# Transformer block with routed experts: first queries spread by GpSimd, loads reordered, maxima and an end chain moved, rings of six

### Which function is being tuned?

```python
# x (4, 512, 128), c (4, 128); 16 heads of 8; 8 experts, w1 (8, 128, 512), w2 (8, 512, 128), two experts for each row
sa, ca, ga, sb, cb, gb = (silu(c) @ wmod) split in six        # ga, gb: size at least 0.25, sign kept
h = layernorm(x) * (1 + ca) + sa
q, k, v = h @ wq + bq, h @ wk + bk, h @ wv + bv               # split in 16 heads
att = softmax(causal(q k^T / sqrt(8)))
y = (att v) @ wo + bo
x = x + ga * (layernorm(y) * gamma + beta)
h = layernorm(x) * (1 + cb) + sb
logits = (h @ gate_w + gate_b) / 0.9
p = softmax of the two largest logits, 0 elsewhere
f = sum over the two experts of p_e * (gelu(h @ w1_e + b1_e) @ w2_e + b2_e)
x = x + gb * (layernorm(f) * ln_g + ln_b)
```

### Which lines change?

- The first batch's queries are copied into `qx` by GpSimd, 16 copies one after the other, in place of 16 DMAs; GpSimd clears two of the four `qx` buffers before them and two between them. The clearing of `v_pad` goes from GpSimd to VectorE.
- The biases come in by two small loads and are repeated by GpSimd copies. ScalarE issues them, `c`, `wmod` and `b1`. The loads of gamma, beta, ln_g, ln_b, the third and fourth x, and the late weights move behind the first `max_rows`. `b1` is turned in slot 3. ScalarE takes its first exponent ahead of the columns.
- `x_rows` is cleared by copies from one cleared region, issued by SyncE in the slots 0 to 11, in place of ScalarE's nine writes from the chip ahead of and among the first pieces.
- Fills and maxima of quad 1, which stood ahead of slot 0, go into its first three units, four in each; those of quad 2 into the next six, two in each.
- The third batch's end chain runs earlier in slots 14 and 15 and includes choices and places, which stood in tiles 0 to 4; the last batch's chain moves up by one tile, and its predecessor's `put_rows` from tile 5 to tile 0.
- The rings of gathered tiles and of results get six buffers each.

```diff
+    FIRST_AT = {2: 2, 4: 4, 7: 6}
+    def fills_of(g, u):
+        if g == 0:
+            return [(1, 4 * u + n) for n in range(4)] if u < 3 else [(2, 2 * u - 6 + n) for n in range(2)] if u < 9 else []
+        return [(g + 2, f) for f in FILL_AT[u]] if g + 2 < G else []
-    XG = 4
-    YR = 4
+    XG = 6
+    YR = 6
...
@@ SyncE
             load_x(0)
             sp.wait_ge(rows_set, 4)
-            sp.dma_start(rows_a[COL_C:NA, :], c).then_inc(rows_in, 16)
-            for dst, src in ((rows_a[COL_BQX:COL_BQX + 4], bq), (rows_k, bk)):
-                for r in range(3):
-                    sp.dma_start(...).then_inc(rows_in, 16)
...
-            sp.dma_start(rows_b1, ...).then_inc(rows_in, 16)
-            sp.dma_start(wmods, wmod).then_inc(mod_in, 16)
...
-            for dst, src in ((gam_all, gamma), (bet_all, beta), (lng_all, ln_g), (lnb_all, ln_b)):
-                sp.dma_start(dst[:], row(src)).then_inc(bcast_in, 16)
-            load_x(2)
...
-            def spread_first(q):
-                if q == 0:
-                    sp.wait_ge(qx_zero, RING)
-                sp.wait_ge(first_lo, 2 * q + 1)
-                for j in range(4):
-                    at = slice(HEAD * j, HEAD * (j + 1))
-                    sp.dma_start(qx[at, q, j, :].bitcast(F32), q_first[q % 2][at].bitcast(F32)).then_inc(qk_in[q], 16)
-            spread_first(0)
-            spread_first(1)
-            spread_first(2)
...
+            def clear_spare():
+                sp.wait_ge(zeros_set, 1)
+                sp.dma_start(regions[0][E].rearrange("(p r) c -> p (r c)", p=P), zeros).then_inc(zero_in[0], 16)
+            def clear(s, n):
+                sp.wait_ge(zero_in[0], 16)
+                sp.dma_start(regions[s][n], regions[0][E]).then_inc(zero_in[s], 16)
+            def load_rest():  # x of batch 2, gamma, beta, ln_g, ln_b, bo, gate_b, wo, gate_w, b2, x of batch 3
...
             max_rows(0)
+            clear_spare()
             for g in range(G):
...
+                if g == 0:
+                    load_rest()
+                if g < E:
+                    clear(0, g)
+                if 3 <= g <= 3 + E:
+                    clear(1, g - 3)
@@ GpSimd
+            for n in range(2):
+                pool.memset(qx[:, n].bitcast(F32), 0.0).then_inc(qx_zero, 1)
             inv_sqrt(x_var, vare_x, rstd_x, x_rstd, 1)
-            for n in range(2):
-                pool.memset(v_pad[:, n], 0.0).then_inc(vpad_clear, 1)
...
+            def spread_first(q):
+                pool.wait_ge(first_lo, 2 * q + 1)
+                pool.wait_ge(qx_zero, q + 1)
+                for j in range(4):
+                    if 4 * q + j > 0:
+                        pool.wait_ge(spread_set, 4 * q + j)
+                    at = slice(HEAD * j, HEAD * (j + 1))
+                    pool.tensor_copy(qx[at, q, j, :], q_first[q % 2][at].bitcast(F32)).then_inc(spread_set, 1)
+            pool.wait_ge(x_rstd, 2)
+            spread_first(0)
+            spread_first(1)
+            pool.wait_ge(spread_set, 8)
+            for n in range(2, RING):
+                pool.memset(qx[:, n].bitcast(F32), 0.0).then_inc(qx_zero, 1)
+            pool.wait_ge(qx_zero, RING)
+            spread_first(2)
+            spread_first(3)
+            pool.wait_ge(spread_set, 4 * QUADS)
+            pool.memset(zeros, 0.0).then_inc(zeros_set, 1)
@@ TensorE
             for f in range(NF):
                 fill(0, f)
-                if f == 4:
-                    first_rows(2)
-                    first_rows(3)
-                if f == 8:
+                if f in (2, 4, 7):
+                    first_rows(FIRST_AT[f])
+                    first_rows(FIRST_AT[f] + 1)
+                if f == 9:
                     project_v(0, hT_set, 1)
-            for f in range(NF):
-                fill(1, f)
...
+            max_turn(0, v_set, 1)
@@ ScalarE
             x_normalise(0)
             turned_x(0)
-            act.wait_ge(zeros_set, 1)
-            clear_first(range(0, 3))
-            for n in range(4):
+            for n in range(2 * QUADS):
                 first_piece(n)
-                if n % 2 == 1:
-                    clear_first(range(3 * (n // 2) + 3, 3 * (n // 2) + 6))
...
@@ VectorE, slots 14 and 15 (soon: the last batch's slots)
+                        if q == 3 and soon:
+                            if u == 5:
+                                choose_first(e)
+                            if u == 6:
+                                choose_second(e)
+                            if u == 7:
+                                sum_up(e)
+                                h2_rows_of(e)
+                            if u == 9:
+                                find_places(e, M[:])
@@ VectorE, tiles
                 if j in (0, 1, 2, 3):
                     divide(last, j, SIDE[j % 2])
-                    if j < 3:
-                        (choose_first, choose_second, sum_up)[j](last - 1)
-                elif j == 4:
-                    find_places(last - 1, s)
...
@@ GpSimd, tiles
-                if j == 2:
+                if j == 0:
+                    put_rows(last - 1)
+                elif j == 1:
                     xb(last)
                 elif j == 5:
-                    put_rows(last - 1)
```

More of the change, by code:

```diff
@@ L164, in build @@
         rows_m = probs[0:1, 1, 2 * T + 2 * P:2 * T + 4 * P].rearrange("o (n p) -> o n p", n=2)
-        rows_b1 = probs[0:E * FC, 1, 2 * T + 4 * P:2 * T + 5 * P]
+        raw_q, raw_k = (probs[0:4, 1, 2 * T + 4 * P + 32 * n:2 * T + 4 * P + 32 * (n + 1)] for n in range(2))
         zeros = probs[:, 1, 2 * T + 5 * P:2 * T + 5 * P + REGION // P * ROW]
@@ L169, in build @@
         wmods = late[:, 1:3].rearrange("p n t -> p (n t)")[:, 0:6 * C]
+        rows_b1 = late[0:E * FC, 2, 2 * P:3 * P]
         bias_lo = late[0:2, 3, :].bitcast(F32R)
@@ L368, in _ @@
-            spread_first(0)
-            spread_first(1)
-            spread_first(2)
-            max_rows(0)
[L372 to L379, removed]
+            regions = [rows_of.rearrange("(n r) c -> n r c", r=REGION) for rows_of in x_rows]
@@ new lines, in clear_spare @@
+            def clear_spare():
[5 more added lines that the diff above has]
+            def load_rest():
+                load_x(2)
+                for dst, src in ((gam_all, gamma), (bet_all, beta), (lng_all, ln_g), (lnb_all, ln_b)):
+                    sp.dma_start(dst[:], row(src)).then_inc(bcast_in, 16)
+                for t in range(TT):
+                    sp.dma_start(bo_raw[:, C * t:C * (t + 1)], bo.rearrange("(o n) -> o n", o=1).to_broadcast([2, C])).then_inc(bias_in, 16)
+                b2_rows = b2.rearrange("(o e) c -> o e c", o=1).to_broadcast([P, E, C])
+                for dst, src in ((gate_b_all[:], row(gate_b)), (wos[:], wo), (gws[:], gate_w),
+                                 (w1s[:].rearrange("p (e f) -> p e f", e=E)[:, :, F:WB], b2_rows)):
+                    sp.dma_start(dst, src).then_inc(late_in, 16)
+                load_x(3)
@@ L457, in _ @@
             pool.memset(wkx, 0.0).then_inc(consts_set, 1)
-            for n in range(2):
-                pool.memset(qx[:, n].bitcast(F32), 0.0).then_inc(qx_zero, 1)
+            pool.wait_ge(raw_in, 32)
+            pool.wait_ge(rows_set, 4)
+            for dst, src in ((rows_a[COL_BQX:COL_BQX + 4], raw_q), (rows_k, raw_k)):
+                pool.tensor_copy(dst.rearrange("q (j r i) -> q j r i", j=4, i=DH)[:, :, 0:3, :],
+                                 src.rearrange("q (j r i) -> q j r i", r=1, i=DH).to_broadcast([4, 4, 3, DH])).then_inc(rows_set, 1)
             pool.wait_ge(consts_set, 4)
@@ L605, in slot @@
                     if e >= 0:
+                        soon = b == B - 1
                         if q == 1 and n == 1:
                             xb(e)
-                        if q == 2 and n == 3:
-                            inv_sqrt(y_var, vare_e, rstd_e, y_rstd, e)
-                        if q == 2 and n == 4:
+                        if q == 2 and n == (2 if soon else 3):
+                            inv_sqrt(e_var, vare_e, rstd_e, e_rstd, 2 * e)
+                        if q == 2 and n == (3 if soon else 4):
                             gated(e)
                             residual(e)
-                        if q == 3 and n == 1:
-                            inv_sqrt(r_var, vare_e, rstd_e, r_rstd, e)
-                        if q == 3 and n == 4:
+                        if soon and q == 2 and n == 4 or not soon and q == 3 and n == 1:
+                            inv_sqrt(e_var, vare_e, rstd_e, e_rstd, 2 * e + 1)
+                        if q == 3 and n == 4 and not soon:
                             h2_rows_of(e)
@@ L650, in side @@
             def side(j):
-                if j == 2:
+                if j == 0:
+                    put_rows(last - 1)
+                elif j == 1:
                     xb(last)
                 elif j == 5:
-                    put_rows(last - 1)
[L655 to L658, removed]
```

(97 more changed lines are left out.)

178 lines of the change are left out of this document (81 added, 97 removed).

### Where does the old version spend its time?

One profiled execution on the slowest core, in us unless ns is written; L12 is line 12 of the kernel. 1 busy time (PEld: TensorE's weight loads), 2 busy tenths in 40 slices (PEclk: granted clock), 3 DMA queues, 4 the chain that ended last, 5 costly groups with the idle time before them and its releaser, 6 DMA issues.

```text
span 441.3 us, 8250 instructions
## 1 busy us (share of the span) xinstructions
PE 308.7 (70%) x2117; PEld 227.1 (51%) x2117; DVE 259.0 (59%) x1084; ACT 201.9 (46%) x478; POOL 207.6 (47%) x277
## 2 busy tenths in 40 slices
PE   0604567999989897798876865969588368988600
PEld 0302335766556464565553533668587267987500
DVE  4312587789667957668786513374377425668342
ACT  1210326668545764457642565433364225566331
POOL 9700005376332641565526455136556755656512
PEclk9999799999999959999968988899699869999955
DMA  2793424323369722642201000112111125222131
GB/s 81 136 279 108 168 52 150 122 56 119 116 191 317 219 96 75 192 123 98 97 1 40 14 1 24 27 32 72 54 32 50 49 68 149 64 56 74 60 95 48
DMA packets 35600, 41.97 MB, mean 95 GB/s; under 512 B 5316, under 2 KB 25075, under 8 KB 35411
## 3 DMA queue, kind: packets, MB, share of 16 engines
q1 hardware_dynamic: 31474, 26.81, 22.6%
q10 hardware_dynamic: 1584, 9.51, 5.7%
q0 software_dynamic: 2496, 5.13, 3.5%
HBM read 22.90 MB, written 21.98 MB: 102 GB/s over the span
## 4 chain that ended last, share of the span: by engine, by line
PE 36%; DVE 20%; issue 12%; SPq 9%; DMA 7%; POOL 7%; ACT 5%; DVEq 2%; POOLq 0%; ACTq 0%
PE O L789 6%; PE X L943 5%; PE S L772 5%; PE X L754 5%; DVE junk L1276 5%; PE S L955 4%; DMA qx<-probs 2%; SPq L335 2%; POOL x_rows L565 2%; DMA y_rows<-probs,put_to 2%; PE M L799 2%; DVEq L1507 1%; DVE probs L1510 1%; ACT probs L1137 1%; SPq L331 1%
## 5 line engine op out<-in xcount | busy, mean ns | idle before, releaser
L1276 DVE CUSTOM_DVE_ANT_0 junk<-X,mask 128x512 f32<-128x512 f32 (+3 forms) x256 | 113.5, 486 | 56.7 <-PE X L754 54.6
L1137 ACT ACTIVATE probs<-S 128x512 f32<-128x512 f32 x160 | 89.4, 604 | 68.2 <-PE S L772 64.3
L495 POOL TENSOR_SCALAR_AFFINE_SELECT probs<-probs 128x512 f32<-128x512 f32 (+1 forms) x80 | 43.7, 552 | 141.8 <-ACT probs L1137 141.7
L754 PE MATMUL X<-kx,qx 126*128 126x512 f32 (+3 forms) x256 | 75.4, 351 | 33.3 <-DMA qx<-probs 22.1
L772 PE MATMUL S<-qx,kx 128*128 128x512 f32 (+3 forms) x256 | 79.7, 379 | 5.1 <-ACT probs L1137 4.9
L1178 ACT ACTIVATE probs<-X,cols 128x128 f32<-128x128 f32 x184 | 52.3, 370 | 55.1 <-PE X L943 55.0
L754 PEld LDWEIGHTS X<-kx,qx 126*128 126x128 f32 x256 | 48.9, 203 | 46.8 <-issue 25.3
L943 PE MATMUL X<-probs 128*128 128x128 f32 x368 | 54.4, 294 | 24.4 <-DVE probs L1510 20.5
L632 POOL DMA_INDIRECT y_rows<-probs,put_to x46 | 45.7, 993 | 43.9 <-DVE probs L1517 36.9
L943 PEld LDWEIGHTS X<-probs 128*128 128x128 f32 x368 | 47.9, 203 | 28.4 <-DVE probs L1510 27.7
L772 PEld LDWEIGHTS S<-qx,kx 128*128 128x128 f32 x256 | 43.3, 199 | 23.8 <-issue 11.4
(11 more groups left out here) (223 smaller groups left out, 397.8 us busy)
## 6 DMA issues: line engine op xcount, KB each, us to landing
x_rows<-probs ACTq DMA_DIRECT2D x9, 516.0 KB, 8.7
x_rows<-x_rows ACTq DMA_DIRECT2D x9, 516.0 KB, 4.5
kx<-k_rows SPq DMA_DIRECT2D x12, 256.0 KB, 2.8
qx<-q_rows SPq DMA_DIRECT2D x48, 64.0 KB, 3.7
probs<-x_rows SPq DMA_DIRECT2D x46, 64.5 KB, 1.8
q_rows<-q_out SPq DMA_DIRECT2D x9, 256.0 KB, 3.0
k_rows<-k_out SPq DMA_DIRECT2D x9, 256.0 KB, 3.0
w1s<-in_L_ffn_w SPq DMA_DIRECT2D x2, 1024.0 KB, 5.6
```

The costliest lines, as they stand in the source:

```text
L495: pool.affine_select(out=v, in_=v, compare_op=ALU.is_ge, fill=0.0, base=0, pattern=pattern, channel_multiplier=-1).then_inc(masked, 1)
L754: mm = pe.matmul(X[:, f % 3, col:col + P * (tile + 1)], qx[0:MAX_ROW, r, head, tile * P:(tile + 1) * P], kx[0:MAX_ROW, r, 0:P * (tile + 1) ...
L1137: act.activation(probs[:, g % 2, u * 512:(u + 1) * 512], S[:, (NU * g + u) % 3], ACT.Exp, scale=SCALE).then_inc(exps, 1)
L1276: dve.tensor_tensor_reduce(out=junk[:, k % 2, 0:width], in0=X[:, f % 3, col:col + width], in1=mask[:, T - width:T], scale=1.0, scalar=LOWE ...
```

### What were the times without the change?

| | |
|---|---|
| time, median of 3 (lowest to highest) | 445.18 us (443.74 to 447.35) |
| profiled execution, time / span | 443.2 us / 441.3 us |
| PE busy | 308.7 us, 70% |
| VectorE busy | 259.0 us, 59% |
| ScalarE busy | 201.9 us, 46% |
| GpSimd busy | 207.6 us, 47% |
| `max_fill`, L1276, x256 | 113.5 us, mean 486 ns |
| scatter of a tile, L632, x46 | 45.7 us, mean 993 ns |
| scatter of routed rows, L565, x32 | 31.1 us, mean 971 ns |
| mean granted TensorE clock | 0.912 |

### Faster or slower?

New time over old: 0.961, so faster.

| | before | changed |
|---|---|---|
| time, median (lowest to highest) | 446.26 us (443.74 to 447.61) | 428.48 us (425.86 to 431.24) |
| ratio, 95% interval | | 0.961 (0.953 to 0.969) |
| profiled execution, time / span | 443.2 / 441.3 us | 431.24 / 429.5 us |
| mean granted TensorE clock | 0.912 | 0.881 |

17.8 us faster, where 445 to 417, so 28 us, was forecast; the time lies 0.5 us inside the upper end of the range of 406 to 429. The profiled execution of the changed kernel is its longest and that of before is shorter than the four in the table, so the two spans differ by 11.8 us only. An execution over 1.5% above the fastest of its kernel is called slow; there are two in this document, 435.75 us with the clearing writes ahead and 448.67 us with the broadcasts moved, and the ratios leave them out.

What follows compares the result with a forecast made beforehand. The prediction gave each of three touched parts its own limit: the start, slots 1 to 15 and the tiles. From 445 us it took 22 for the start, 0 for the slots and 6 for the tiles: 417 us, range 406 to 429.

Steps and rivals of the forecast that it cites:

- First fill at 19 to 20 us, 20 us won: Start: without spreading DMAs and early clearing writes, the first fill moves from 39.6 us to 19 or 20, about 20 won.
- First rows 5 to 8 us earlier, because the clearing writes no longer hold ScalarE: Start: first pieces came at 22 to 25 us behind ScalarE's clearing writes; without both delays, first rows come near 17 us.
- First exponent near 37 us: Start of slot 0: without quad 1's fills and DMA wait, 26.6 us after the first fill become about 17, 9 more won.
- VectorE would pay 7 us in slot 0: Slot 0: 32 maxima in place of 16 add 8 us of VectorE; idle time takes up a little, 7 charged.
- the net of 22 us: Start as a whole: 20 for the first fill, plus 9 for the first exponent, less 7 for slot 0.
- 9 won for 7 paid: Quad 1's fills and maxima moved into slot 0: 9 us gained before the first exponent, 7 us charged in slot 0.
- Slots 1 to 15 count 0: Slots 1 to 15: same work as before, and VectorE free for the added choices in 14 and 15; 0 us.
- a delay of the maxima in SyncE's queue: All slots, part of the strongest contrary case: copies and clears delay max_rows and loads 1.5 us per slot; 447 us, slower 0.01.
- The third batch's end chain free in slots 14 and 15, tiles 6 us shorter: Slots 14, 15 and tiles: added choices find VectorE free, 0; moved choices and places, six buffers, earlier last chain bring 6 us.

### Why the prediction came out as it did

The main cause of the outcome, 17.8 us less, is the start: the first fill of row maxima starts 21.6 us earlier (39.6 to 18.0 us) because the small loads ahead of everything come sooner and three things that made each other slower are gone: SyncE's broadcasts ahead of the DMAs that spread the first queries, ScalarE's clearing writes beside them, and the spreading DMAs themselves, in whose place GpSimd copies. Of that lead, 22.5 us at the first quad's outputs, 7.3 us were lost again at once because fourteen late loads now stand ahead of the third quad's maxima. With those loads moved behind these maxima the kernel took 423.3 us.

The time lies inside the forecast range by 0.5 us, and one of its four executions, of 431.2 us, outside. The gain forecast was 28 us: the start came as forecast, two of the terms behind it did not.

- **First fill at 19 to 20 us, 20 us won.** Right within 2 us: 18.0 us, 21.6 won. Four kernels lead from one to the other. With the broadcasts alone moved in the kernel before, the spreading DMAs were issued 9.4 us earlier and the fill came at 36.5 us, 3.1 won. With everything changed but the spreading DMAs it came at 23.6 us, 12.9 more. Of these, 5.5 us is the head of the chain, which the prediction did not have (the transposed x of batch 0 is written from 10.6 us on instead of 16.1; TensorE's first transposes had waited 8.7 us for small loads and now wait 4.6). The other 7.4 us is by this estimate the clearing writes in the DMA engines, with what else was reordered; no run took them alone out of the kernel before. GpSimd's copies brought the last 5.5 us. Once the copies do the spreading, the writes matter little: put back ahead they cost the fill 3.9 us, of which 1.7 stood ahead of the first write, so 2.2 at most.
- **First rows 5 to 8 us earlier, because the clearing writes no longer hold ScalarE.** The first rows of the keys came 8.4 us earlier (24.45 to 16.03 us), but 5.5 us of that is the head of the chain. The writes are the smaller share.
- **First exponent near 37 us.** The time was right, 36.9 us, in part by luck: the stretch from the fill took 18.8 us where about 17 were forecast, and the fill was 1 to 2 us early. The reason given, that the second quad's fills and the wait for its DMAs no longer stand ahead, holds in part. With those fills put back ahead it came at 38.9 us, so they account for 2.0 us of the 7.8 us won between first fill and first exponent; the other 5.8 came with the rest of the change, in which the waits for the second quad's spreading DMAs (3.2 us of TensorE's time) also fell away.
- **VectorE would pay 7 us in slot 0.** The size was right, 6.9 us up to the first outputs, and so the net of 22 us was met at 22.5. But TensorE was the fuller engine, 26.2 of 28.3 us busy. With these fills and maxima put back ahead of slot 0, quad 0's outputs came 3.4 us earlier: what was forecast as 9 won for 7 paid was in truth a loss up to there. That kernel took 425.9 us, which its spread does not tell from 428.5.
- **Slots 1 to 15 count 0.** This is the step that failed. From slot 3 to slot 14 it held, the lead was 15.2 us at both ends. But the broadcasts, x and late weights were counted only as gone from the start, not as placed ahead of something else. These late loads took SyncE from 56.0 to 62.4 us, the third quad's maxima waited until 66.0 us to be issued, and TensorE stood for 5.9 us, 7.3 us of the slot. With the late loads moved behind these maxima that wait was gone, one of 1.9 us came in the slot behind, and the whole kernel was 5.2 us shorter in the medians, 3.1 us between two executions at the same mean clock. The prediction had named a delay of the maxima in SyncE's queue, but as 1.5 us in every slot, as the way to a slower kernel; it came once, and large. The Trainium skill, page "DMA: Bandwidth & Descriptors", section "Queues, rings and completion order", says that descriptors of one issuing engine's ring are consumed in ring order on each DMA engine. The trace fits that and does not prove it: the maxima, issued at 66.0 us behind loads that kept the DMA engines 97% busy from 56 to 66 us, released TensorE only at 71.3 us.
- **The third batch's end chain free in slots 14 and 15, tiles 6 us shorter.** The first of these is part of the 0 that failed. VectorE had the time, but TensorE takes its work in order, and it waited 4.0 us for the normalised rows and 2.0 us for the sums of ranks with the scores behind them. From quad 13's outputs to quad 15's it took 28.5 us against 20.6 before and 22.2 with the chain put back to its old places. The part behind was 4.5 us shorter in the profiled executions, and some 10 us shorter at an equal clock of 0.87 (152.4 and 152.8 us in two kernels with the packed chain, 162.2 with it put back). With the whole chain put back the kernel took 430.2 us, so the packing is worth 1.7 us or nothing, where 0 for the slots and 6 for the tiles were forecast. The rings of six brought nothing that is to be seen, 162.2 us behind the slots with them at 0.87 and 160.7 with rings of four at 0.88; they were not tried alone.

By the trace the sum is 22.5 at the start, less 7.3 for the late loads, less 7.9 for the last slots, plus 4.5 (in the profiled executions) to 10 (at an equal clock) behind them: 12 to 17 us; measured 17.8 in the medians, forecast 28.

### What carries over to other kernels?

When a load is moved out of the way of one transfer, look for the next one that will stand behind it in the same queue, and put bulk loads behind the small transfer that an engine will need first. A chain moved to where its engines idle still stops the engine that takes its links in program order: price each link's latency on that engine, not the busy time. Several causes that hold one another, here queue order, full DMA engines and the transfers themselves, show little when one alone is changed (3.1 us of 21.6 for the broadcasts, 5.5 for the transfers, 2.2 at most for the clearing writes), so a single undo does not give a cause's share of the whole.

### What did the runs show of the hardware?

- Spreading DMAs issued 9.4 us earlier, into DMA engines that were 94% busy, landed up to 8.7 us after their issue, and at least 1.9 us after it; 4.8 us was the most when they were issued later. A GpSimd copy of 32 x 512 took 0.61 us, and four in a row 2.6 us.
- The same code behind the slots took 148.4 and 149.2 us at a granted clock of 0.89, 152.4 and 152.8 at 0.87, and 156.2 at 0.85 (1.00 is 2.4 GHz, and the other level 1.2 GHz), though TensorE was busy for only two thirds of it. That is as much as most of the parts of this change are worth, so compare a stretch in two executions at one clock.
- Three small VectorE instructions took 0.35 to 0.49 us where they had ended before GpSimd's clears of `qx` began (3.5 us), and 3.6 to 3.8 us where they had started 0.6 to 0.8 us later, so that the clears began beside them; they ended as the clears ended, though the code has them wait for nothing of GpSimd's clears. Everything behind came 1.7 to 1.9 us later. Why one engine held the other is not shown here.
